# Four constant-matrix matmuls of a fused stage, fed with high and low parts that POOL makes

### What does this kernel compute?

```python
def _layernorm(x, axis=-1, eps=1e-05):
    m = jnp.mean(x, axis=axis, keepdims=True)
    v = jnp.var(x, axis=axis, keepdims=True)
    return (x - m) / jnp.sqrt(v + eps)
...
    h = _L0_tok_ref(x, ...)
    h = h + _L0_attn_ref(_layernorm(h, axis=-1), ...)   # begins with a second layer norm
    h = h + _L0_ffn_ref(_layernorm(h, axis=-1), ...)
    return h
```

### What does the change do?

The constant matrices `centre` and `mean` are written in the type F32R, whose matmul is one instruction. The moving operand of each of the four matmuls is split into a high part in F32R and the rest, also in F32R, and each f32 matmul becomes two F32R matmuls that add up in PSUM. POOL makes both parts, by a copy and a subtraction; for the first norm of pair 0 ScalarE and VectorE make them. The splits of `h` are made some slots ahead (steps 6 and 9), those of the squares in the step that makes the squares (steps 0 and 11).

```diff
-        centre = pool.sbuf("centre", [P, P])
-        mean = pool.sbuf("mean", [P, P])
+        centre = pool.sbuf("centre", [P, P], F32R)
+        mean = pool.sbuf("mean", [P, P], F32R)
...
+            casts = [0]
+
+            def split(x, hi, lo, done):
+                casts[0] += 1
+                gp.tensor_copy(hi[:, :], x).then_inc(hi_cast, 1)
+                gp.wait_ge(hi_cast, casts[0])
+                gp.tensor_tensor(lo[:, :], x, hi[:, :].bitcast(F32), ALU.subtract).then_inc(done, 1)
+
             for s in range(SLOTS):
                 for p, k in steps(s):
+                    if k == 0:
+                        gp.wait_ge(squares1, p + 1)
+                        if p >= 1:
+                            gp.wait_ge(variances1, p)
+                        split(squared1[:, :], sq1_hi, sq1_lo, sq1_split)
+                    if k == 6 and p + 1 < PAIRS:
+                        gp.wait_ge(centred1, p + 1)
+                        split(columns(hT, (p + 1) * PAIR, PAIR), h1_hi, h1_lo, h1_split)
+                    if k == 9:
+                        gp.wait_ge(h_made, p + 1)
+                        if p >= 1:
+                            gp.wait_ge(centred2, p)
+                        split(columns(hT, p * PAIR, PAIR), h2_hi, h2_lo, h2_split)
+                    if k == 11:
+                        gp.wait_ge(squares2, p + 1)
+                        if p >= 1:
+                            gp.wait_ge(variances2, p)
+                        split(squared2[:, :], sq2_hi, sq2_lo, sq2_split)
...
-                    pe.matmul(centre_ps[:, :], centre[:, :], h, start=True, stop=True).then_inc(centred1, 1)
+                    pe.wait_ge(h1_split, p + 1)
+                    pe.matmul(centre_ps[:, :], centre[:, :], h1_hi[:, :], start=True, stop=False)
+                    pe.matmul(centre_ps[:, :], centre[:, :], h1_lo[:, :], start=False, stop=True).then_inc(centred1, 1)
...
-                    pe.wait_ge(squares1, p + 1)
-                    pe.matmul(even_ps[:, :], mean[:, :], squared1[:, :], start=True, stop=True).then_inc(variances1, 1)
+                    pe.wait_ge(sq1_split, p + 1)
+                    pe.matmul(even_ps[:, :], mean[:, :], sq1_hi[:, :], start=True, stop=False)
+                    pe.matmul(even_ps[:, :], mean[:, :], sq1_lo[:, :], start=False, stop=True).then_inc(variances1, 1)
...
+            act.activation(h1_hi[:, :], columns(hT, 0, PAIR), ACT.Copy).then_inc(hi_made, 1)
             act.wait_ge(made, 5)
...
-            dve.memset(mean[:, :], 1.0 / P).then_inc(made, 1)
+            dve.wait_ge(hi_made, 1)
+            dve.tensor_tensor(h1_lo[:, :], columns(hT, 0, PAIR), h1_hi[:, :].bitcast(F32), ALU.subtract)\
+               .then_inc(h1_split, 1)
             dve.memset(ones[:, :], 1.0).then_inc(made, 1)
+            dve.wait_ge(made, 2)
+            dve.tensor_scalar(mean[:, :], ones[:, :], 1.0 / P, None, ALU.mult).then_inc(made, 1)
```

More of the change, by code:

```diff
@@ L1193, in fused_stage @@
         bias_re = pool.sbuf("bias_re", [P, 1])
+        h1_hi, h1_lo, h2_hi, h2_lo, sq1_hi, sq1_lo, sq2_hi, sq2_lo = (
+            pool.sbuf(name, [P, PAIR], F32R)
+            for name in ("h1_hi", "h1_lo", "h2_hi", "h2_lo", "sq1_hi", "sq1_lo", "sq2_hi", "sq2_lo"))
         squared1 = pool.sbuf("squared1", [P, PAIR])
@@ L1248, in fused_stage @@
         prepared = pool.sem("prepared")
+        h1_split = pool.sem("h1_split")
+        h2_split = pool.sem("h2_split")
+        sq1_split = pool.sem("sq1_split")
+        sq2_split = pool.sem("sq2_split")
+        hi_cast = pool.sem("hi_cast")
         centred1 = pool.sem("centred1")
@@ L1288, in fused_stage @@
         hi_made = pool.sem("hi_made")
+        w1_cast = pool.sem("w1_cast")
         lo_made = pool.sem("lo_made")
@@ L1391, in step @@
             def step(p, k):
-                h = columns(hT, p * PAIR, PAIR)
                 if k == 0:
@@ L1434, in step @@
                         pe.wait_ge(X2_made, p)
-                    pe.wait_ge(h_made, p + 1)
-                    pe.matmul(centre_ps[:, :], centre[:, :], h, start=True, stop=True).then_inc(centred2, 1)
+                    pe.wait_ge(h2_split, p + 1)
+                    pe.matmul(centre_ps[:, :], centre[:, :], h2_hi[:, :], start=True, stop=False)
+                    pe.matmul(centre_ps[:, :], centre[:, :], h2_lo[:, :], start=False, stop=True).then_inc(centred2, 1)
                 if k == 12:
@@ L1440, in step @@
                         pe.wait_ge(v_made, 2 * p + 4)
-                    pe.wait_ge(squares2, p + 1)
-                    pe.matmul(odd_ps[:, :], mean[:, :], squared2[:, :], start=True, stop=True).then_inc(variances2, 1)
+                    pe.wait_ge(sq2_split, p + 1)
+                    pe.matmul(odd_ps[:, :], mean[:, :], sq2_hi[:, :], start=True, stop=False)
+                    pe.matmul(odd_ps[:, :], mean[:, :], sq2_lo[:, :], start=False, stop=True).then_inc(variances2, 1)
                 if k == 14:
@@ L1739, in _ @@
                     dve.wait_ge(experts.loaded, experts.loads * DMA)
-                    dve.tensor_copy(w1_hi[:, :, :], w1_raw[:, :, :]).then_inc(hi_made, 1)
+                    dve.tensor_copy(w1_hi[:, :, :], w1_raw[:, :, :]).then_inc(w1_cast, 1)
                     dve.wait_ge(b1_turned, 1)
@@ L1743, in _ @@
                 if s == 10:
-                    dve.wait_ge(hi_made, 1)
+                    dve.wait_ge(w1_cast, 1)
                     dve.tensor_tensor(w1_lo[:, :, :], w1_raw[:, :, :], w1_hi[:, :, :].bitcast(F32), ALU.subtract)\
```

### What did one profiled run look like?

The page is one execution under the profiler, slowest core; times in us unless marked ns, Lnnn a source line. Parts: engine busy times, 40 slices in busy tenths (PEclk is TensorE's granted clock), DMA queues, the critical chain, the costliest instruction groups (busy, mean ns, idle before and its releaser), DMA issues. The chain is left out here.

```text
span 3087.6 us, 60607 instructions
## 1 busy us (share of the span) xinstructions
PE 2925.8 (95%) x19562; PEld 2255.0 (73%) x19562; DVE 2225.2 (72%) x7474; ACT 2115.3 (69%) x6298; POOL 1704.7 (55%) x2809
## 2 busy tenths in 40 slices
PE   5899999999999999999999999999999599999999
PEld 3676776777777777777777777776677277777778
DVE  4777777788878888878787888888886355555554
ACT  3666666777777777777777777776676366666664
POOL 5677777666766666666766666666666211101010
PEclk9999999999999999999999999999999699999999
DMA  2000000000000000000000000000000100000000
GB/s 61 8 7 8 8 7 7 5 1 22 1 2 1 1 1 2 22 2 1 2 1 2 1 1 1 1 1 2 1 1 1 28 4 8 8 8 8 8 8 11
DMA packets 23130, 21.16 MB, mean 7 GB/s; under 512 B 3754, under 2 KB 19746, under 8 KB 22818
## 3 DMA queue, kind: packets, MB, share of 16 engines
q1 hardware_dynamic: 20770, 13.10, 1.5%
q0 software_dynamic: 2048, 4.20, 0.9%
HBM read 13.09 MB, written 4.19 MB: 6 GB/s over the span
## 5 line engine op out<-in xcount | busy, mean ns | idle before, releaser
L443 POOL TENSOR_SCALAR lay_probs<-lay_probs,lay_inverse 128x256 f32<-128x256 f32 (+1 forms) x2048 | 889.4, 455 | 681.9 <-DVE lay_inverse L708 666.2
L896 ACT ACTIVATE lay_probs<-lay_probs,lay_least 128x256 f32<-128x256 f32 (+1 forms) x2048 | 903.4, 442 | 466.2 <-DVE lay_least L699 466.1
L699 DVE CUSTOM_DVE_ANT_0 lay_probs<-lay_ps_unit,lay_mask 128x256 f32<-128x256 f32 (+1 forms) x2048 | 589.9, 353 | 58.3 <-PE lay_ps_unit L506 56.6
L713 DVE COPY lay_probsT<-lay_ps_unit 128x512 f32<-128x512 f32 x512 | 351.4, 687 | 182.3 <-PE lay_ps_unit L531 179.9
L506 PEld LDWEIGHTS lay_ps_unit<-lay_K,lay_Q 64*128 64x128 f32 x4096 | 334.6, 187 | 129.7 <-issue 91.8
L506 PE MATMUL lay_ps_unit<-lay_K,lay_Q 64*128 64x256 f32 (+1 forms) x4096 | 409.3, 338 | 12.1 <-DVE lay_probsT L713 12.1
L896 ACT ACTIVATION_READ_ACCUMULATOR lay_probs<-lay_probs,lay_least 128x1 f32 x2048 | 382.6, 187 | 0.0
L433 POOL TENSOR_TENSOR lay_hidden_lo<-lay_hidden,lay_hidden_hi 128x512 fp32r<-128x512 f32 x256 | 324.3, 1287 | 22.3 <-ACT lay_hidden_hi L889 22.3
L409 POOL TENSOR_TENSOR lay_O_lo<-lay_O,lay_O_hi 128x512 fp32r<-128x512 f32 x256 | 330.2, 1290 | 0.7 <-ACT lay_O_hi L918 0.7
L550 PE MATMUL lay_ps_head<-lay_probsT,lay_V 128*64 128x256 f32 x2048 | 324.9, 396 | 0.9 <-DVE lay_probsT L713 0.9
L1375 PEld LDWEIGHTS fus_ps_y<-all_expert_w,fus_hidden 128*128 128x128 f32 x2048 | 266.5, 191 | 20.5
(11 more groups left out here) (279 smaller groups left out, 6437.3 us busy)
## 6 DMA issues: line engine op xcount, KB each, us to landing
out<-fus_total SPq DMA_DIRECT2D x16, 256.0 KB, 2.3
first_raw<-in_L_tok_W SPq DMA_DIRECT2D x8, 256.0 KB, 4.8
first_raw_q<-in_L_tok_Wq SPq DMA_DIRECT2D x4, 256.0 KB, 2.7
first_raw_k<-in_L_tok_Wk SPq DMA_DIRECT2D x4, 256.0 KB, 3.0
first_raw_v<-in_L_tok_Wv SPq DMA_DIRECT2D x4, 256.0 KB, 3.8
first_raw_o<-in_L_tok_Wo SPq DMA_DIRECT2D x4, 256.0 KB, 4.6
all_expert_w<-in_L_ffn_w SPq DMA_DIRECT2D x1, 1024.0 KB, 5.3
all_expert_w<-in_L_ffn_w SPq DMA_DIRECT2D x8, 128.0 KB, 4.7
```

Source lines behind the costliest of these rows:

```text
L443: gp.tensor_scalar(probs[k % 2][:, a:b], probs[k % 2][:, a:b], inverse[k % 2][:, q:q + 1], 1.0, ALU.mult, ALU.mult)\
L699: dve.tensor_tensor_reduce(out=probs[k % 2][:, a:b], in0=unit_ps[k % 2][h][:, own:own + width], in1=mask[:, 2 * P - width:2 * P], scale=SC ...
L713: dve.tensor_copy(probsT[k % 2][:, 0:4 * P], unit_ps[k % 2][0][:, :]).then_inc(turned_out[0], 1)
L896: act.activation(own, own, ACT.Exp, bias=least[k % 2][:, q:q + 1], scale=-1.0, accum_out=sums[k % 2][:, q:q + 1]).then_inc(exped, 1)
```

### What were the times without the change?

| what | value |
|---|---|
| time before, median of 3 (range) | 3085.84 us (3085.26 to 3086.33) |
| the profiled execution, its time and its span | 3089.49 us, 3087.6 us |
| busy over the span: TensorE, VectorE, ScalarE, POOL | 2925.8, 2225.2, 2115.3, 1704.7 us |
| 2420 to 2460 us (opening of the fused stage): TensorE busy, POOL busy, granted clock | 21.64 of 40 us, 6.67 us, 0.72 |
| 2500 to 2560 us: TensorE busy, POOL busy, granted clock | 58.78 of 60 us, 6.14 us, 1.00 |
| 2600 to 2660 us: TensorE busy, POOL busy, granted clock | 57.56 of 60 us, 7.52 us, 1.00 |
| one pair in the steady part, on the chain of waits (2601.70 to 2641.37 us) | 39.67 us |

### Did it help?

About level: a run takes 0.48% less time than it did.

The changed kernel took 3070.89 us (median of 5 runs, 3070.24 to 3074.34) against 3086.3 us before: a ratio of 0.9952, 95% interval 0.9938 to 0.9967, or 15.4 us faster.

What follows compares the result with a forecast made beforehand. TensorE was taken to set the steady pace (58.8 of 60 us busy); 1.4 us a pair over about 14.5 pairs gives 20 us, less 2 us lost in the opening: -18 us, so 3068 us, range 3059 to 3079.

Steps and rivals of the forecast that it cites:

- The price of the matmuls: Steady pairs: two one-instruction matmuls take 0.46 us where one f32 matmul held the chain 0.86 us, saving 0.40 us each.
- POOL's splits are hidden in the steady part: Steady part: eight new POOL operations a pair fit, as POOL is busy only 7.5 of 60 us.
- The tightest, of the second squares: Split of second squares: 2.3 us with hand-overs, done about 2608.6 us, a microsecond before TensorE wants it.
- The fourth matmul: Averaging of the second squares: its 0.40 us a pair counted half, since ScalarE is busy with a table load behind it.
- everything behind the opening: Steady part after the opening: 1.4 us a pair over about 14.5 pairs, 20 us gained.
- The opening: Start of the fused stage: splits add some 2.3 us each, shortened matmuls return about 1.1 us; 2 us lost, part hidden.
- The two mis-sized terms: Averaging of the second squares, its 0.40 us a pair counted half; and the stage's opening, 2 us lost.
- The strongest way to a slower time: POOL's copies at twice their price beside VectorE, second squares' split 2 us late each pair: 3097 us; slower given 0.06.
- 0.9 us counted: POOL's copy in each split: bounded by 0.52 and 1.28 us and put at 0.9 us.

### Why the prediction held, and where its steps were off

The prediction was 3068 us, 18 us faster, in a range of 3059 to 3079 us; the kernel took 3070.89 us, 15.4 us faster. The main cause of the gain is shorter TensorE work on the chain that sets the pace, for three of the four matmuls: one pair of the steady part fell from 39.67 to 38.52 us, and with the matmuls put back to f32 behind the same splits it was 39.68 us.

- **The price of the matmuls was right.** Two one-instruction matmuls for one f32 matmul of 0.86 us were to take 0.46 us; the centring took 0.47 us. The Trainium skill's page "FP8 and Floating Point Precision", section "TensorE Precision Notes", says that true fp32 takes four passes through the array. The trace comes near it: 0.86 us for the f32 matmul is 3.7 times the 0.23 us of one of one instruction.
- **That POOL's splits are hidden in the steady part was right.** The tightest, of the second squares, was to come a microsecond early. Its copy began at 2599.67 us and took 0.61 us, its subtraction began at 2600.36 us and took 1.27 us, so it ended at 2601.63 us, and TensorE began on it at 2602.76 us. With all splits made and waited for, but the matmuls left in f32, a pair took 39.68 us, as before.
- **The fourth matmul was mis-sized: counted half, it gave nothing.** That ScalarE would swallow part of its 0.40 us was foreseen; it swallowed all of it. The averaging of the second squares lies beside a longer run on ScalarE: a hidden unit's activation, two table loads of 1.28 us around the logarithm, the exponential, three steps of the drive and the next hidden unit's activation, which TensorE waits for. Before, TensorE's own work and ScalarE's run ended within 0.06 us of each other; now TensorE is done 0.33 us before ScalarE and waits 0.38 us more in each pair. With that matmul alone put back to f32 a pair took 38.50 us; with it alone changed, 39.71 us. With ScalarE's logarithm and exponential replaced by copies, so that its run was the shorter one, the same matmul was worth 0.40 us a pair (38.00 against 38.40 us). So a pair gained 1.15 us and not 1.4 us, and everything behind the opening 16.8 us and not 20 us. The three that count make about 17 us by their prices (behind the opening, 28 first-norm matmuls at 0.40 us and 15 second-norm centrings at 0.39 us).
- **The opening was mis-sized: 2 us lost were forecast, 4.35 us were measured** (73.32 against 68.97 us, from the stage's first instruction to the first centring of pair 2, one profiled execution each). The forecast was a net of about 2.3 us for each split against 1.1 us given back by each shortened matmul, part of it hidden. Splits stand on the chain there, since no expert work lies between the squares and their averaging: for the first squares of pair 1 TensorE waited 3.09 us on POOL, where it had waited 0.78 us on ScalarE. With the matmuls of that stretch kept whole and unsplit the opening took 69.97 us; with the splits made but the matmuls in f32, 76.51 us. So the splits, with all that follows from them, cost 7.54 us, and the shorter matmuls gave back about 3.2 us of it.
- **Two terms of the opening were not in the forecast.** One is that the clock changes: from 40 to 60 us of the stage the granted clock was 0.83 before, 0.58 with the splits, and 0.83 again with that stretch kept whole. Matmuls that the change does not touch show what this is worth: the output projection of pair 0 took 1.10, 2.05 and 1.10 us, the convolution of pair 1 took 2.74, 4.17 and 2.74 us, and that of pair 0 5.46, 4.49 and 5.46 us. That makes 1.41 us lost with the splits, as an estimate from these three. The other is VectorE beside POOL. One small VectorE operation (`fus_reaches`, 128x32), 0.19 us each time before, took 1.27 us, from 2462.61 to 2463.88 us, beside POOL's subtraction for `h` of pair 2, from 2462.58 to 2463.84 us; it stands on the chain of the changed kernel. With the opening's matmuls kept whole that split is still made and the operation took 1.28 us, which is about the 1.0 us by which that opening stayed longer than before. That POOL's subtraction held it up is read from the two ends that coincide; no run takes the two apart.
- **About 3 us of the difference do not show in the stage, and the total came out closer than its steps partly by luck.** The stage gained 12.4 us in the profiled executions, the medians differ by 15.4 us. The two mis-sized terms alone would have put the gain at 12.4 us against the 18 us forecast. What lies ahead of the stage is one program in all of these kernels, but it ended anywhere from 2395.49 to 2402.59 us in the profiled executions, and before was the latest of them. The kernel before itself ranged from 3081.93 to 3089.89 us in 19 runs. The changed kernel, and each of the four variants of it that keep the logarithm, did better against before in its median than in its stage, by 0.9 to 3.0 us. Whether the part ahead of the stage follows from the change, say from where the code lies, or the one profiled stage of before is not typical, was not tried and stays open.

The strongest way to a slower time, that copies at twice their price would hold TensorE up by 2 us a pair, did not come about. The copies of the squares took 0.62 us in the mean and those of `h` 0.82 us, against 0.9 us counted.

### What carries over to other kernels?

A matmul that shares its stretch with a longer chain on another engine gives nothing until that chain is shortened: ahead of a change, follow both to the point where they meet, here TensorE's next wait for ScalarE, and count only the difference of their ends. An idle engine can make high and low parts for nothing where a pipeline leaves time between producer and consumer, but the pipeline's filling has no such time, and there the whole latency shows. Compare a stage from its own first instruction, since the part ahead of it may move by more than the change is worth.

### What did the runs show that was not expected?

- A copy on POOL of 128x512 f32 values into the one-instruction format took 0.61 us in the steady part, about half of the 1.27 us of the subtraction; one of the two copies of `h` in each pair took 1.07 us.
- A change of ScalarE's function costs its table load and little more. The activation ahead ended at 2602.84 us, the load began at 2602.85 us and took 1.28 us, and the logarithm behind it began at 2604.15 us. The Trainium skill's page "ScalarE: Activation LUTs", section "What ACT_TABLE_LOAD costs", puts a switch at about 2.66 us with a drain; the load agrees with its 1283 ns, but the next function began 1.30 us after the load's start here, and the measurement decides.
- Work given to an idle POOL shows on VectorE too. In the steady part the same small VectorE operation took 0.49 us instead of 0.19 us once in each pair, and ended 0.05 us behind a subtraction of POOL's (2616.52 and 2616.47 us); it cost nothing there, as a pair took 39.68 us with all splits made and the matmuls in f32, against 39.67 us before.
- The splits lowered the granted clock in the opening, whatever the format of the matmuls: from 40 to 60 us of the stage it was 0.83 before, 0.58 with the splits and 0.59 with the splits made but the matmuls left in f32, though TensorE was recorded as busy no less (9.58, 10.07 and 11.04 of 20 us). Before, the clock was at its upper level (0.99 from 2438.59 to 2445.59 us) after two f32 projections of the recurrent state, begun at 2435.52 us behind 7.31 us of idle time. In the changed kernel the same two began at 2427.32 us behind 7.36 us of idle time, and the clock stayed at its lower level (0.50 from 2423.93 to 2452.93 us). What kept it there is not shown.
